# Fewer blocks held in SBUF, none from row 9 on, and the wide hi buffers two steps earlier

**Profiler page.** One profiled execution on the slowest core, in us unless ns is written; L12 is line 12 of the kernel. 1 busy time (PEld: TensorE's weight loads), 2 busy tenths in 40 slices (PEclk: granted clock), 3 DMA queues, 4 the chain that ended last, 5 costly groups with the idle time before them and its releaser, 6 DMA issues.

```text
span 996.6 us, 8579 instructions
## 1 busy us (share of the span) xinstructions
PE 841.3 (84%) x2734; PEld 506.6 (51%) x2734; DVE 647.7 (65%) x921; ACT 487.2 (49%) x592; POOL 129.9 (13%) x124
## 2 busy tenths in 40 slices
PE   0087787897998989899988888997999997999996
PEld 0032332342443555555655554555766664777774
DVE  0421511513325687979796686966988889889996
ACT  6442043051330728273733535248697644498782
POOL 3000000000000000000100000000010109444432
PEclk9999999999999999999999999998999999999998
DMA  9999999999999999999997888889999999688692
GB/s 366 421 417 420 420 419 421 420 420 421 416 420 420 417 421 417 419 410 420 376 409 254 326 313 315 298 307 364 419 405 420 404 408 370 249 326 329 267 386 114
DMA packets 56491, 372.81 MB, mean 374 GB/s; under 512 B 6400, under 2 KB 6400, under 8 KB 12544
## 3 DMA queue, kind: packets, MB, share of 16 engines
q1 hardware_dynamic: 56448, 372.27, 92.9%
HBM read 368.05 MB, written 4.19 MB: 374 GB/s over the span
## 4 chain that ended last, share of the span: by engine, by line
PE 46%; DMA 31%; DVE 14%; ACT 4%; issue 3%; SPq 1%; POOL 0%; ACTq 0%; DVEq 0%; POOLq 0%
DMA slot<-adj_dram 25%; PE prod L494 13%; DVE slot_r L587 7%; PE prod L507 7%; PE prod L509 7%; PE prod L511 7%; DMA slot<-flat_dram 6%; PE resident L494 5%; PE resident L507 2%; ACT slot L791 2%; PE resident L511 2%; PE resident L509 2%; ACT hi L784 2%; DVE part L580 1%; DVE part L581 1%
## 5 line engine op out<-in xcount | busy, mean ns | idle before, releaser
L494 PE MATMUL prod<-slot,y 128*128 128x512 f32 x676 | 310.8, 600 | 35.2 <-DMA slot<-adj_dram 28.7
L784 ACT ACTIVATE hi<-slot 128x1024 fp32r<-128x1024 f32 x212 | 217.2, 1052 | 194.7 <-DMA slot<-adj_dram 147.3
L587 DVE TENSOR_TENSOR slot_r<-slot,hi 128x1024 fp32r<-128x1024 f32 x212 | 259.8, 1250 | 78.7 <-ACT hi L784 78.1
L791 ACT ACTIVATE slot<-slot 128x2048 f32<-128x2048 f32 (+3 forms) x122 | 172.3, 1413 | 237.3 <-DMA slot<-flat_dram 237.3
L494 PEld LDWEIGHTS prod<-slot,y 128*128 128x128 f32 x676 | 127.0, 192 | 180.4 <-issue 171.3
L595 DVE TENSOR_TENSOR acc<-acc,prod 128x512 f32<-128x512 f32 x164 | 111.2, 680 | 113.4 <-PE prod L494 109.2
L507 PE MATMUL prod<-hi,y_hi 128*128 128x512 f32 x322 | 152.4, 473 | 29.3 <-DVE slot_r L587 29.0
L509 PE MATMUL prod<-slot_r,y_hi 128*128 128x512 f32 x430 | 171.3, 398 | 0.0
L494 PE MATMUL resident<-slot,y 128*128 128x512 f32 x256 | 118.3, 598 | 13.6 <-DMA slot<-adj_dram 13.6
L511 PE MATMUL prod<-hi,y_lo 128*128 128x512 f32 x322 | 127.6, 396 | 0.0
L507 PEld LDWEIGHTS prod<-hi,y_hi 128*128 128x128 f32 x322 | 61.7, 191 | 69.8 <-issue 59.2
(11 more groups left out here) (72 smaller groups left out, 614.7 us busy)
## 6 DMA issues: line engine op xcount, KB each, us to landing
slot<-adj_dram SPq DMA_DIRECT2D x256, 1024.0 KB, 11.0
slot<-flat_dram SPq DMA_DIRECT2D x87, 1024.0 KB, 11.2
xin<-x_dram SPq DMA_DIRECT2D x16, 256.0 KB, 6.6
slot<-x_dram SPq DMA_DIRECT2D x16, 256.0 KB, 7.6
out_dram<-slot SPq DMA_DIRECT2D x16, 256.0 KB, 5.5
lam_sb<-lam_dram SPq DMA_DIRECT2D x1, 0.5 KB, 2.9
```

The costliest lines, as they stand in the source:

```text
L494: mm = pe.matmul(bank(x), y[:, p, k * D:(k + 1) * D], slots[b.slot][:, k * W:(k + 1) * W], start=(begins and done == 1), stop=(last and do ...
L587: nc.vector.tensor_tensor(slots_r[b.slot][:, cols], slots[b.slot][:, cols], hi_part(n, F32), ALU.subtract).then_inc(lo_ready, 1)
L784: nc.scalar.activation(hi_part(n), slots[b.slot][:, h * HALF:(h + 1) * HALF], ACT.Copy).then_inc(hi_ready, 1)
L791: ins = nc.scalar.activation(part_of, part_of, ACT.Copy, accum_out=flat_sum[:, b.r, k, j:j + 1])
```

**Starting point.**

| | before |
|---|---|
| median of three runs | 995.23 us |
| the profiled execution, its own time | 998.41 us |
| its span | 996.6 us |
| PE busy | 841.3 us (84%) |
| DVE busy | 647.7 us (65%) |
| ACT busy | 487.2 us (49%) |
| DMA | 372.81 MB, mean 374 GB/s |
| loads of adj blocks | 256 in the product layout, 87 flat |
| ACT row sums of flat blocks (L791) | 172.3 us, 122 instructions |
| DVE row sums, first half added (L580) | 47.2 us, 1243 ns each |
| chain that ended last | PE 46%, DMA 31%, DVE 14%, ACT 4%, issue 3% |

**Computes.**

```python
# x: (8192, 128), adj: (8192, 8192), all float32
lambda_max = 1.0 + relu(lambda_)
alpha = (2.0 * lambda_max - 2.0) / lambda_max
beta = 2.0 / lambda_max
Ak = alpha * I + beta * adj
row_sum = Ak.sum(axis=1)
d = power(row_sum, -0.5)            # inf -> 0
A = d[:, None] * Ak * d[None, :]
out = layernorm(x + A @ x)
```

**Change tried.** The diagonals held without a test go from four to three, the limit on held blocks from 12 to 10, and the rows whose blocks may be held end at row 8 in place of row 10. The two slots that serve as four further `hi` buffers (eight in place of four) are taken from step 9 on in place of step 11. Nothing else differs.

```diff
 SLOTS = 17
-BAND = 4
-HELD_MAX = 12
+BAND = 3
+HELD_MAX = 10
 LEAD = 4
...
-FLAT_FROM = 11
-WIDE_FROM = 11
+FLAT_FROM = 9
+WIDE_FROM = 9
 WIDE_SLOTS = 2
```

**Estimate beforehand.** Bound by loads up to about 500 us, by neither engine nor queue from 500 to 700 us; 11 us from slots and 2 to 4 us from splits, against 3 to 5 us later: 10 us less, 985 us, range 974 to 1001.

**Effect.** Faster: a run takes 1.8% less time than it did.

The changed kernel takes 977.08 us (median of four runs, 976.7 to 977.95) against 995.62 us (four runs) for the kernel before: a ratio of 0.9819, 95% interval 0.9802 to 0.9836, or 18.5 us less. Its profiled execution has a span of 975.0 us against 996.6 us.

What follows compares the result with a forecast made beforehand.

Steps and rivals of the forecast that it cites:

- The place and the mechanism: 500 to 700 us: neither engine nor queue binds; PE releases a slot, then waits for load, ACT and DVE.
- five turning slots before and seven or more after: Steps 3 to 8: seven slots rotate in place of five, nine or more in steps 9 and 10; 11 us less expected.
- the early 5 us: Two blocks read once more by step 5, where the queue is full, cost 2 x 2.5 = 5 us.
- two thirds of 17 us: To the end of step 10: a queue that stays full would save 17 us; two thirds of it, 11 us, expected.
- Fewer DVE sums let more halves be split: Steps 8 and 9: nine DVE row sums fewer, about 16 more halves split, 2 to 4 us less of PE.
- The later stages lose 3 to 5 us: Steps 11 and 14 cover the row-sum chain with fewer products, the last stage gets four more: 3 to 5 us lost.
- The strongest way to slower: Splits and row chains, not slots, hold PE at 500 to 700 us: 1005 us; slower in all given 0.15.

**Why the prediction was right on the direction and short on the size.**

The main cause of the gain is that more slots turn in steps 7 to 10, at about 480 to 700 us. The kernel before with nothing altered but the slots' numbers, so that the two slots of the additional hi buffers are set aside in step 11 and not in step 7, took 972.5 us against 997.3 us, ratio 0.974 (0.971 to 0.977): more than the change's own 18.5 us. Its loads, held blocks, splits and instruction order are those of the kernel before; in steps 7 to 10 at least five loads are issued from a slot's release to its refill in place of three. PE's waits for the splits of blocks that had just landed fell, from 480 to 700 us, from 29.3 to 10.5 us. Below, a row's scaling (the start of POOL's power of its sums, once a step) serves as a mark of time.

- *The place and the mechanism: a release, a load of 4.9 us, a split on ACT and DVE, and PE waits for it.* Right. From 500 to 700 us PE was busy for 169.4 us before and 188.1 us after, with the DMA share up from 0.85 to 1.00. The Trainium skill, page "Perfetto Trace Analysis", section "Optimization Strategy", reads such a trace the same way: consistent bubbles "can mean there isn't enough SBUF/PSUM for the next tile to be allocated (buffer count, tile sizes)". The trace agrees: waits that recurred on PE, the engine that should be full, fell from 29.3 to 10.5 us with two slots more.
- *The forecast counted five turning slots before and seven or more after, and gave the step 11 us, the early 5 us already taken off.* This is the term that was mis-sized. It took 17 slots less those held and missed the two that the plan reserves for hi buffers from step 7 on before (from step 5 on after), so the step that mattered was from three to five. That alone won 27.0 us between the scalings of rows 8 and 11, and 25.4 us with the 1.6 us that its kernel was late at row 8. The whole change scaled row 11 35.0 us earlier, 8 to 10 us of it moved work, so 25 to 27 us net for slots and relief together, where 11 plus 2 to 4 were forecast. The 11 us were two thirds of 17 us, the time that a full queue would save on the loads up to step 10 (ended at 700 us before, at 683 us after). The fraction had no row behind it, and the queue gave all of it: by the mean rates (389 GB/s up to 710 us, 413 GB/s up to 686 us) the bytes of these loads had moved by about 710 us before and 686 us after, an estimated 24 us.
- *Two additional reads in the load-bound part cost 5 us.* Right: the changed kernel scaled row 8 at 533.7 us in place of 528.6 us.
- *Fewer DVE sums let more halves be split, worth 2 to 4 us.* Too narrow. The 16 halves came in steps 8 and 9 (40 to 56), but steps 4 and 5 split 12 fewer (34 to 22), which the forecast didn't look at. And the relief counts by DVE's time itself: with 22 us of DVE work put back into steps 8 and 9 and the splits kept, the changed kernel took 985.4 us, 8.3 us more. That prices DVE's time and isn't the relief's share of the gain, since the 16 halves, about 20 us of DVE, stayed. Without free slots the relief is worth little: with only the rows from 9 on read flat, the first eleven of step 8's loads had the room of before, three loads to a refill at the least, and the step won 3.8 of 61.6 us, where slots alone won 12.3 us.
- *The later stages lose 3 to 5 us.* Borne out as far as the traces go, though no run measured it alone. From the scaling of row 11 to the end the changed kernel needs 13.4 us more, but has three products more left there, 2.8 to 3.4 us of PE each, so 3 to 5 us remain. With the slots alone, and no block read more, rows 11 to 15 took 113.3 us and the rest 180.2 us, as before (117.8 and 189.2 us in the changed kernel), so the loss comes with the changed plan and not with arriving there earlier. At 750 to 800 us PE is busy for 41.4 of 50 us with the queue full at 412 GB/s; the kernel before had such a dip at the same row (42.8 us at 800 to 850 us), but without the wait of 6.9 us in it.
- *The strongest way to slower, splits and row chains holding PE so that the slots bring nothing, 1005 us.* It didn't come: slots alone brought 2.6%.

The total came 8 us under the forecast 985 us, within the range of 974 to 1001 us. The parts of the change don't add: with only the limit of held blocks changed the kernel took 977.0 us, with only the rows 978.7 us, with both and the earlier hi pair 977.1 us. By the plan each part already opens the short stage (the first in steps 7 to 10, the second in steps 9 and 10). That what both add is paid back in reads, 5, 9 and 13 more, is argued and not measured by itself. The earlier hi pair itself gave nothing: with it back at step 11 the changed kernel took 976.2 us, and steps 9 and 10 took 43.6 and 43.4 us against 43.6 and 43.2.

Part of what PE won is clock. The granted clock in the kernel before was 0.93, 0.97, 1.00 and 0.93 of full speed in the four stretches of 50 us from 500 to 700 us, since PE fell to the lower of its two levels, 1.2 GHz, after waits for splits of 3.9 us at 522 us, 2.8 us at 546 us, 4.6 us at 560 us and 5.7 us at 679 us. In its chain a matmul then takes 0.43 us, and 0.23 to 0.24 us elsewhere, as in these two lines (start us, us, what):

```profile
560.71 0.43 PE prod L509
565.07 0.24 PE prod L509
```

In the changed kernel the granted clock was 0.99 over the same 200 us. With the slots alone it was 0.97, and in the kernel before 0.96. How much of the gain is clock no run separates. The Trainium skill, page "TensorE: Matmul & The Clock Gate", section "Why this matters for your kernels", advises against idle gaps of PE between bursts of matmuls because the clock drops; the trace agrees, and also at 750 to 800 us of the changed kernel, where the clock was 0.91 around a wait of 6.9 us.

**What to carry to other kernels.**

Count the buffers that really turn, stage by stage, from the allocation itself: here a reservation made by a rule on "any block that will be used later" took two of five slots four steps too early, and no line of the profile names it. Where an engine waits in small pieces and the queue is idle at the same time, try more room before less work: the same instructions in other slots gave more than 13 additional reads did. And when a change buys room with traffic, look at the later stages for its price: here 3 to 5 us after row 11, which the kernel with slots alone did not pay.

**What the runs showed that was not expected.**

- The room has a steep price curve. With at least two loads to a refill in steps 3 to 10 the changed kernel took 1052.8 us. With at least three in steps 7 to 10 the kernel before took 995.6 and 997.3 us (medians), with at least five 972.5 us. At least nine and twelve in steps 9 and 10, with 13 more reads, gave 977.1 us.
- The median time from issue to landing of a 1 MB block went from 11.0 to 17.2 us in the changed kernel, which is faster and moves more (417 against 331 GB/s at 550 to 600 us), and to only 11.7 us in the still faster kernel with the slots alone. So this time says neither how slow a transfer is nor how good the kernel.
- 22 us of DVE work put into two steps in which DVE was busy for 77 of 91 us made these steps 17 us longer, but the kernel only 8.3 us.
